# Attention 3: the transposes of x and of k and the copy of x at other places in the orders of TensorE and ScalarE

## What was changed

In TensorE's order, x of batch s+3 is transposed ahead of the first product with v of batch s, where it stood behind it; and the transposes of k (`transpose_qk(nx, 1)`) come between the transposes of the third and the fourth unit of probabilities, where they stood behind both. In ScalarE's order the copy of the transposed x stands ahead of the fourth unit's exponentials, where it stood behind them. The order of the uses of the two `pA` banks stays.

```diff
@@ attn3_pe, body
             out_project(pr)
-        if s.exists():
-            probs_v(s, 0)
         if n3.exists():
             transpose_x(n3)
+        if s.exists():
+            probs_v(s, 0)
         if nx.exists():
             transpose_qk(nx, 0)
         if s.exists():
             transpose_p(s, 2)
-            transpose_p(s, 3)
         if nx.exists():
             transpose_qk(nx, 1)
+        if s.exists():
+            transpose_p(s, 3)
         if n2.exists():
             project(n2, 1)
@@ attn3_act, body
             keep_y(pr)
-        if s.exists():
-            exp(s, 3)
         if n3.exists():
             nc.scalar.copy(K.xT[:, n3.par, :], taken("xT")[:, 0:T]).then_inc(K.a_done, 1)
+        if s.exists():
+            exp(s, 3)
         if nx.exists():
             keep_qkT(nx, 0)
```

More of the change, by code:

```diff
@@ L1554, in body @@
             out_project(pr)
+        if n3.exists():
+            transpose_x(n3)
         if s.exists():
             probs_v(s, 0)
-        if n3.exists():
-            transpose_x(n3)
         if nx.exists():
@@ L1642, in body @@
             keep_y(pr)
+        if n3.exists():
+            nc.scalar.copy(K.xT[:, n3.par, :], taken("xT")[:, 0:T]).then_inc(K.a_done, 1)
         if s.exists():
             exp(s, 3)
-        if n3.exists():
-            nc.scalar.copy(K.xT[:, n3.par, :], taken("xT")[:, 0:T]).then_inc(K.a_done, 1)
         if nx.exists():
```

## The computation

```python
x = x + _L3_xattn_ref(_layernorm(x, axis=-1), ctx_1024, ...)

def _L3_xattn_ref(emb, context, Wq, Wk, Wv, Wu, bu, qn_w, qn_b, kn_w, kn_b):
    ...
    q = (emb @ Wq.T).reshape(B, SQ, N_HEADS, KQ_DIM).transpose(0, 2, 1, 3)
    k = (context @ Wk.T).reshape(B, SK, N_HEADS, KQ_DIM).transpose(0, 2, 1, 3)
    v = (context @ Wv.T).reshape(B, SK, N_HEADS, KQ_DIM).transpose(0, 2, 1, 3)
    q = _layernorm(q, qn_w, qn_b)
    k = _layernorm(k, kn_w, kn_b)
    attn = jnp.einsum('bhqd,bhkd->bhqk', q, k) * scale
    attn = jax.nn.softmax(attn, axis=-1)
    out = jnp.einsum('bhqk,bhkd->bhqd', attn, v)
    out = out.transpose(0, 2, 1, 3).reshape(B, SQ, N_HEADS * KQ_DIM)
    return out @ Wu.T + bu
```

## Where the time went without the edit

| | before |
|---|---|
| median of 3 runs | 1187.25 us |
| profiled execution, its own time | 1192.3 us |
| profiled execution, span | 1190.5 us |
| PE (TensorE matmul) busy | 924.3 us (78%) |
| DVE (VectorE) busy | 748.5 us (63%) |
| POOL (GpSimd) busy | 663.5 us (56%) |
| ACT (ScalarE) busy | 633.1 us (53%) |

### Its profile

One profiled execution on the slowest core, in us unless ns is written; L12 is line 12 of the kernel. 1 busy time (PEld: TensorE's weight loads), 2 busy tenths in 40 slices (PEclk: granted clock), 3 DMA queues, 4 the chain that ended last, 5 costly groups with the idle time before them and its releaser, 6 DMA issues.

```text
span 1190.5 us, 30812 instructions
## 1 busy us (share of the span) xinstructions
PE 924.3 (78%) x9301; PEld 674.2 (57%) x9301; DVE 748.5 (63%) x2735; ACT 633.1 (53%) x1915; POOL 663.5 (56%) x904
## 2 busy tenths in 40 slices
PE   2645999850983888767858999769488999999868
PEld 1522555540982555547836666569255656666657
DVE  5854777861433787843447768534668777777655
ACT  2742566530542677723325676324266777777753
POOL 3744576556656888545485666454654544544510
PEclk9975999975995899967958999879789999999989
DMA  3073000001225100002260000022100000000001
GB/s 114 19 315 117 3 0 0 1 32 49 77 82 204 28 23 23 2 28 64 80 262 12 10 7 4 24 58 58 40 19 6 9 9 4 9 9 8 1 1 36
DMA packets 50354, 54.90 MB, mean 46 GB/s; under 512 B 7248, under 2 KB 43600, under 8 KB 49232
## 3 DMA queue, kind: packets, MB, share of 16 engines
q1 hardware_dynamic: 39840, 29.01, 7.7%
q10 hardware_dynamic: 6320, 16.30, 3.7%
q0 software_dynamic: 4096, 8.40, 2.3%
HBM read 34.02 MB, written 19.66 MB: 45 GB/s over the span
## 4 chain that ended last, share of the span: by engine, by line
PE 38%; POOL 20%; issue 18%; DVE 13%; ACT 5%; DMA 3%; SPq 1%; ACTq 1%; POOLq 1%; DVEq 0%
PE bank L1039 6%; POOL shared L1796 5%; PE bank L1049 5%; POOL early L1790 3%; PE bank L217 3%; PE bank L1483 3%; POOL rows_in L1368 3%; DVE shared L580 3%; PE bank L276 2%; POOL qs L699 1%; PE bank L234 1%; POOL ks L699 1%; PE bank L255 1%; PE bank L286 1%; PE bank L187 1%
## 5 line engine op out<-in xcount | busy, mean ns | idle before, releaser
L407 ACT ACTIVATE shared<-bank 128x512 f32<-128x512 f32 x192 | 104.3, 595 | 49.2 <-PE bank L264 46.4
L1381 POOL TENSOR_TENSOR shared<-early,one 128x512 f32<-128x512 f32 x85 | 88.3, 1041 | 69.9 <-PE bank L1039 69.8
L1796 POOL TENSOR_TENSOR shared<-shared,rec 128x512 f32<-128x512 f32 x64 | 78.7, 1246 | 72.6 <-DVE rec L1690 72.6
L1612 ACT ACTIVATE shared<-bank,m 128x128 f32<-128x128 f32 x256 | 90.8, 380 | 48.6 <-DVE m L1685 48.6
L586 DVE TENSOR_REDUCE m<-bank 128x4 f32<-128x512 f32 x128 | 82.0, 682 | 35.6 <-PE bank L234 35.4
L1790 POOL TENSOR_TENSOR early<-early 128x1024 f32<-128x1024 f32 x32 | 60.7, 1897 | 75.7 <-ACT early L1589 75.6
L699 POOL TENSOR_TENSOR ks<-qkv,one 128x384 bf16<-128x384 f32 x96 | 69.5, 724 | 52.4 <-PE bank L208 33.7
L580 DVE CUSTOM_DVE_ANT_0 shared<-bank,amf 128x128 bf16<-128x128 f32 x256 | 56.8, 286 | 30.3 <-issue 30.3
L699 POOL TENSOR_TENSOR qs<-qkv,one 128x384 bf16<-128x384 f32 x96 | 69.2, 720 | 3.8
L276 PE MATMUL bank<-shared,vaug 128*32 128x128 f32 x1536 | 64.7, 288 | 0.3 <-ACT shared L407 0.3
L1685 DVE TENSOR_REDUCE m<-bank 128x4 f32<-128x512 f32 x64 | 41.2, 685 | 35.2 <-PE bank L1502 34.9
(11 more groups left out here) (349 smaller groups left out, 2820.6 us busy)
## 6 DMA issues: line engine op xcount, KB each, us to landing
rows_in<-w SPq DMA_DIRECT2D x4, 2048.0 KB, 14.7
rows_in<-shared SPq DMA_DIRECT2D x85, 64.0 KB, 1.6
ctx<-in_ctxT SPq DMA_DIRECT2D x64, 64.0 KB, 1.8
early<-in_w ACTq DMA_DIRECT2D x2, 2048.0 KB, 9.4
w<-in_w ACTq DMA_DIRECT2D x2, 2048.0 KB, 14.2
early<-in_w ACTq DMA_DIRECT2D x3, 1024.0 KB, 17.6
early<-rows_in SPq DMA_DIRECT2D x46, 64.0 KB, 1.8
extra<-rows_in SPq DMA_DIRECT2D x39, 64.0 KB, 1.8
```

Source lines behind the costliest of these rows:

```text
L407: nc.scalar.activation(K.pt[:, u % 2, :], K.pC[u % 2][:, :], ACT.Exp).then_inc(K.exp_done, 1)
L1381: nc.gpsimd.tensor_tensor(K.w1t[:, j % 2, :], F.w1[:, bass.ds(e, 1), :].rearrange("p a n -> p (a n)"), K.one[:, :].to_broadcast([D, 4 * T] ...
L1612: op = nc.scalar.activation(K.pt[:, u % 2, a * T:(a + 1) * T], K.pS[u % 2][:, a * T:(a + 1) * T], ACT.Exp, bias=K.m[:, h:h + 1], accum_out ...
L1796: nc.gpsimd.tensor_tensor(p, p, K.rec[:, 4 * u:4 * u + 4].unsqueeze(2).to_broadcast([T, 4, T]), ALU.mult).then_inc(K.p3_ready.sem, 1)
```

## A guess before measuring

TensorE was taken to bound attention 3, busy 16.49 us of each 17.64 us step. A gain of 0.6 us in 15 steps, 9 us, gave 1178 us, between 1173 and 1186.

## On the chip

New time over old: 0.9871, so faster.

With the change the kernel takes 1175.9 us (median of 6 runs, 1169.82 to 1182.6) beside 1189.13 us for the kernel before (6 runs, 1182.94 to 1196.99). The ratio is 0.9871, 95% interval 0.9832 to 0.991: 15.3 us off 1189.13, with an interval of 10.7 to 20.0 us.

What follows compares the result with a forecast made beforehand.

Steps and rivals of the forecast that it cites:

- The mechanism: Attention 3: k transposes run earlier, ScalarE's 0.71 us wait goes, its k copy and the k projection begin some 0.6 us earlier.
- the number of steps: Attention 3: the gain of 0.6 us returns in each of 15 steps, 9 us in all.
- removing the q transposes' wait for x: Attention 3, TensorE: the 0.43 us wait in some 12 steps goes, but alone this only brings TensorE sooner to the next wait.
- The term that was mis-sized: Attention 3, ScalarE: k copy and projection 0.6 us sooner a step, with 0.1 us taken off for x's copy delaying the fourth exponentials.
- The slower end: Attention 3: ScalarE waits for x's transpose, later copies and k projection come 0.3 us later, 1192 us; slower by over 0.5%: 0.07.

## Afterwards

### Why the prediction was right in its direction and short in its size

The prediction was 1178 us, between 1173 and 1186, and the kernel took 1175.9 us. The mechanism held: k, transposed sooner by TensorE, is copied sooner by ScalarE, and the projection behind that copy starts sooner. The size of that gain in a step was too small, and the number of steps too large.

**The main cause.** The gain comes from the move of the k transposes alone. With only these moved, the kernel took 1180.23 us against 1190.42 us before (ratio 0.9897, 0.9864 to 0.993), and a step of attention 3 fell from 17.64 to 16.81 us, exactly as with the whole change. Before, k stood in TensorE's order behind the fourth unit of probabilities, for which TensorE waited 0.27 us a step until GpSimd had multiplied them. ScalarE, done with q, stood idle 0.71 us a step until k was transposed, and the projection of a later batch's k then waited 0.43 us for ScalarE's copy, which frees the PSUM bank that it writes. With k ahead, TensorE's wait ahead of the fourth unit is filled with work, and ScalarE starts the copy with no wait (with the whole change its idle time there, between 900 and 1120 us, fell from 9.5 to 0.5 us). That this start decides was shown by delaying it again: with another copy of 0.57 us put ahead of it, and TensorE's order left as in that fast kernel, the projection waited 0.51 us and the step went back up to 17.29 us. The total of that run, 1186.94 us against 1186.2 us before, shows no gain where the step gives 3.9 us; a lower granted clock in its executions accounts for some 2 us by an estimate, the rest is open.

**The copy of x gives nothing.** The change also transposes and copies x sooner. The prediction said that removing the q transposes' wait for x (0.43 us a step) only brings TensorE sooner to the next wait. That is what happened: with x alone moved the kernel took 1193.0 us against 1190.42 us (ratio 1.0025, 0.9996 to 1.0054) and the step stayed at 17.64 us. Next in TensorE's order are the third unit's transposes, and GpSimd's multiplication lets them start no sooner than 3.85 us after the unit's first exponential; a wait of 0.57 us for it took the place of the one for x.

**The term that was mis-sized.** The prediction let the copy of k and the projection begin 0.6 us sooner in each step: the 0.71 us of idle time, less 0.1 us because the copy of x delays the fourth exponentials. Measured were 0.80 us for the copy and 0.82 us for the projection. Two things were wrong in it (times are counted from the first exponential of the step's third unit):
- The fourth exponentials do begin 0.16 us later, at 1.69 us in place of 1.53 us. But the copy of x stood in the same ScalarE stretch before, only behind them, so the copies of q begin at 3.06 us and the small activations at 4.65 us in both kernels. With x alone moved the fourth unit's transposes, too, begin at 4.78 us as before. The deduction should have been zero.
- The idle time that the profile lists is counted from the end of one record to the start of the next. Without a wait, in the kernel after, ScalarE starts the copy of k 0.09 us before the end of the record ahead of it (979.76 against 979.63 + 0.22). A removed wait returns this overlap too: 0.71 + 0.09 = 0.80 us.

**The number of steps.** The prediction counted 15 steps; 15 times 0.83 us would be 12.4 us, and the stage became 10.8 us shorter (276.1 to 265.3 us), as much as 13 such steps. From the first to the last of the first 15 output projections there are 14 distances from start to start. Twelve of them shrink by 0.81 to 1.01 us, 10.1 us in all, the first one grows by 0.31 us, and the last one stays, 18.23 us before and 18.22 us after. Ahead of the first projection 1.0 us more is gained. In the last distance the gain is made and lost again. Before:

```profile
1124.64 2.05 PE L1529 MATMUL bank<-wu,w 128*128 128x128 f32 x16
...
1132.89 1.16 PE L1502 MATMUL bank<-w,early 64*128 64x128 f32 x16 [1.10 <-ACT w L1603]
...
1138.41 0.66 PE L1511 MATMUL bank<-consts,shared 128*128 128x128 f32 x4 [3.34 <-POOL shared L1796]
```

With the change:

```profile
1107.51 2.05 PE L1529 MATMUL bank<-wu,w 128*128 128x128 f32 x16
...
1114.76 1.16 PE L1502 MATMUL bank<-w,early 64*128 64x128 f32 x16 [0.66 <-ACT w L1604]
...
1121.28 0.68 PE L1511 MATMUL bank<-consts,shared 128*128 128x128 f32 x4 [4.33 <-POOL shared L1797]
```

The scores (L1502) begin 8.25 us behind the output projection before and 7.25 us after. But VectorE, in both kernels, works on a norm of x ahead of the row maxima and takes these 10.19 us behind the projection in both, and so the probabilities are ready no sooner: TensorE's wait for GpSimd grows from 3.34 to 4.33 us. Too small a gain a step and too many steps partly cancelled; 9 us was predicted.

**The total.** The ratio stands for 10.7 to 20.0 us, the stage accounts for 10.8 us. The first profile after was also 6.3 us ahead when the stage began, but a second profile of the same kernel began it at 866.9 us against 866.4 us before, and that time its ratio was 0.9895 (0.9817 to 0.9972). What lies ahead of the stage scatters by up to 10 us over six profiles, with no regard to the change and along with the granted clock there (0.85 to 0.87). That the prediction came within 2.1 us of the measured time is in part luck, by this scatter and by the two errors that cancelled.

**The slower end** of 1192 us, the rival that the prediction named, did not come. It needed ScalarE to stand waiting for the transpose of x, which TensorE does behind the output projection. With the change the copy of x begins 0.15 us after the copy of the projection's result began (976.18 against 976.03), and no wait is listed ahead of it.

### What to carry to other kernels

When two engines with fixed orders feed each other, ask of a wait whether the next thing in that order would be ready without it: here 0.43 us of TensorE's waiting for x moved to a wait for GpSimd one group later and nothing was won. Look for an instruction that stands behind a wait it doesn't need, and whose result another engine is standing idle for; moving the k transposes into such a wait took 0.83 us off each 17.64 us step. When sizing such a move, follow the offsets from one fixed event in both orders: here the copy of x, which only changed places within an unbroken stretch of ScalarE, delayed nothing behind that stretch.

### What the runs showed of the hardware

The wait that took the place of the one for x ends with a GpSimd instruction that took 1.93 us, where the median of this line in the kernel before is 1.04 us. The timeline of the kernel with x alone moved, GpSimd's multiplication of the third unit and that of the fourth:

```profile
982.33 1.93 POOL L1796 TENSOR_TENSOR shared<-shared,rec 128x512 f32<-128x512 f32 x1 [2.09 <-DVE rec L1690]
...
984.22 1.03 POOL L1796 TENSOR_TENSOR shared<-shared,rec 128x512 f32<-128x512 f32 x1
```

and VectorE's normalisation of k beside the first of them:

```profile
982.16 1.19 DVE L1710 TENSOR_TENSOR early<-early,rh 128x1024 f32<-128x1024 f32 x1
```

The same shape takes 1.93 us in one and 1.03 us in the other. VectorE's product began 0.17 us before the slow one and ended at 983.35; 1.03 us from there is 984.38, close to the 984.26 us at which the slow one ended. During the fast one VectorE ran a sum over one operand. The Trainium skill, "SBUF — State Buffer", section "Summary: rules for kernel authors", says that a VectorE instruction with two SBUF inputs and a GpSimd instruction that reads SBUF block each other for the whole length of the one issued first; these three records agree with it (1.93 against 1.03 us). The last step has no next k to normalise. There, in the kernel before, VectorE ran nothing beside the third unit's multiplication, and it took 1.04 us:

```profile
1145.51 1.04 POOL L1796 TENSOR_TENSOR shared<-shared,rec 128x512 f32<-128x512 f32 x1 [5.75 <-DVE rec L1690]
```

No run took the two instructions apart in a steady step, so what that would be worth is not shown. The slow multiplication would explain why the copy of x could not help: the third unit's transposes stand behind it.
